# Attention and expert routing in one kernel: queries centred by a matrix product, first expert tiles taken from four groups and started inside the last routing

**Profile.** One profiled execution on the slowest core, in us unless ns is written; L12 is line 12 of the kernel. 1 busy time (PEld: TensorE's weight loads), 2 busy tenths in 40 slices (PEclk: granted clock), 3 DMA queues, 4 the chain that ended last, 5 costly groups with the idle time before them and its releaser, 6 DMA issues. The chain is left out here.

```text
span 149.4 us, 4109 instructions
## 1 busy us (share of the span) xinstructions
PE 129.0 (86%) x1080; PEld 118.7 (79%) x1085; DVE 119.1 (80%) x549; ACT 110.1 (74%) x381; POOL 92.2 (62%) x126
## 2 busy tenths in 40 slices
PE   0998799979879889515999999999999999999991
PEld 0365587878869877414999999999999999999980
DVE  0579878999998889969998999888788788788620
ACT  3364877989789574344688888888888888888760
POOL 7348883388787777776822785555555555555563
PEclk9999999999999999955799999999999999999998
DMA  4899999997111111115431332222222222200010
GB/s 120 187 411 402 421 440 431 424 371 170 58 41 37 58 56 55 60 55 124 114 80 54 77 92 87 74 57 76 68 62 68 68 72 65 73 35 18 35 32 0
DMA packets 12150, 19.54 MB, mean 131 GB/s; under 512 B 2241, under 2 KB 8900, under 8 KB 11616
## 3 DMA queue, kind: packets, MB, share of 16 engines
q1 hardware_dynamic: 9392, 14.72, 29.4%
q0 software_dynamic: 2304, 4.37, 8.6%
q10 hardware_dynamic: 432, 0.20, 0.7%
HBM read 14.36 MB, written 5.37 MB: 132 GB/s over the span
## 5 line engine op out<-in xcount | busy, mean ns | idle before, releaser
L475 POOL DMA_INDIRECT out<-ob,oidx x39 | 39.5, 1013 | 33.4 <-DVE ob L913 31.6
L616 ACT ACTIVATE act<-bank,w1s 128x128 f32<-128x128 f32 x156 | 44.5, 369 | 10.5 <-PE bank L1200 10.3
L1200 PE MATMUL bank<-htt,w1s 128*128 128x128 f32 x312 | 42.7, 281 | 0.0
L1213 PE MATMUL bank<-w2s,act 128*128 128x128 f32 x312 | 41.3, 275 | 0.3 <-ACT act L616 0.3
L1200 PEld LDWEIGHTS bank<-htt,w1s 128*128 128x128 f32 x312 | 39.3, 198 | 0.3 <-ACT htt L607 0.3
L433 POOL DMA_INDIRECT table<-rows,slot x32 | 32.4, 1012 | 11.0 <-issue 10.2
L1213 PEld LDWEIGHTS bank<-w2s,act 128*128 128x128 f32 x312 | 38.0, 192 | 0.5 <-ACT act L616 0.5
L895 DVE COPY w1s<-w 128x516 f32 x39 | 18.1, 465 | 9.6 <-ACT act L616 8.3
L600 ACT ACTIVATE hln<-hx 128x128 f32<-128x128 f32 x39 | 19.7, 507 | 1.7 <-DMA hx<-table 1.7
L899 DVE COPY w2s<-w 128x512 f32 x39 | 19.1, 489 | 0.0
L913 DVE SCALAR_TENSOR_TENSOR ob<-bank,gp,xz 128x128 f32<-128x128 f32 x39 | 13.2, 339 | 4.2 <-PE bank L1213 4.2
(11 more groups left out here) (142 smaller groups left out, 203.2 us busy)
## 6 DMA issues: line engine op xcount, KB each, us to landing
hx<-table SPq DMA_DIRECT2D x39, 67.0 KB, 2.1
w<-in_w SPq DMA_DIRECT2D x1, 2064.0 KB, 18.4
w<-in_w SPq DMA_DIRECT2D x1, 2048.0 KB, 22.6
xs<-in_x SPq DMA_DIRECT2D x3, 512.0 KB, 7.3
ct<-in_ctx_t SPq DMA_DIRECT2D x1, 1024.0 KB, 11.3
cn<-in_ctx_n SPq DMA_DIRECT2D x1, 1024.0 KB, 13.8
out<-ob,oidx POOLq DMA_INDIRECT x39, 2.3
table<-zrow SPq DMA_DIRECT2D x1, 536.0 KB, 27.3
```

What stands on the lines that cost most here:

```text
L475: nc.gpsimd.indirect_dma_start(out=out, out_offset=bass.IndirectOffsetOnAxis(ap=oidx[u][:, 0:1].bitcast(U32), axis=0), in_=ob[u][:, :], in ...
L616: last = nc.scalar.activation(act[u][:, cs], up_ps[u][:, cs], ACT.Gelu, bias=w1s[u][:, F + c:F + c + 1])
L1200: last = nc.tensor.matmul(up_ps[u][:, cs], w1s[u][:, cs], htt[u][:, :], start=True, stop=True)
L1213: last = nc.tensor.matmul(dn_ps[u][:, 0:D], act[u][:, cs], w2s[s % STEP][:, cs], start=(c == 0), stop=(c == FC - 1))
```

**Timings so far.**

| what | value |
|---|---|
| median of the runs | 151.29 us |
| the profiled execution | 151.26 us, span 149.4 us |
| busy: PE, DVE, ACT, POOL | 129.0, 119.1, 110.1, 92.2 us |
| first group's scores begin on PE | 8.85 us |
| residual sums of groups 0, 4, 5, 6, 7 begin on DVE | 17.19, 43.39, 49.51, 54.83, 60.33 us |
| last scatter of the first part begins on POOL | 73.69 us |
| DMA by slices of 3.7 us, from 7.5 to 33.6 us | 371 to 440 GB/s |
| granted PE clock | 0.74 from 60 to 66 us, 0.50 from 66 to 70, 0.61 from 70 to 74, 1.00 in the stretches listed before and from 74 to 130 us |

**Task.**

```python
# x, ctx: (32, 128, 128); mask True = masked out
q = layernorm(x)
s = einsum('bqd,bkd->bqk', q, ctx) / sqrt(128)
s = where(mask, -1e9, s)
a = einsum('bqk,bkd->bqd', softmax(s), ctx)
x = x + tanh(g_xattn) * (einsum('bdl,ol->bdo', a.swapaxes(-1, -2), W_merge) + b_merge)
h = layernorm(x)                       # 4096 tokens
logits = h @ Wr                        # 8 experts
e = argmax(logits); p = max(softmax(logits))
y = gelu(h @ W1[e] + b1[e]) @ W2[e] + b2[e]      # 128 -> 512 -> 128
out = x + tanh(g_ffn) * p * y
```

**Patch.** The queries are no longer normed. A second copy of x, with the features on the partitions, is loaded, and one product with the matrix I - 1/128 takes the mean off; one over the deviation becomes the scale of the softmax's exponential, and the row maximum is multiplied by it. The merge weights of groups 1 to 5 are scaled by ScalarE, in four instructions, where VectorE did it in one. GA is 4, so the first set is 9 tiles and the second 30. SyncE reads the starts of up to six tiles at once. The first two tiles' norms, the first two transposes and the first up products stand inside the last iteration of the first part, the first tile's weights are staged one iteration earlier, and the order of loads and calls changes with it.

```diff
-GA = 5
+GA = 4
...
+ACT_WEIGHTS = (1, 2, 3, 4, 5)
...
+            load_in("qt", 0)
             load_x(0)
-            load_x(1)
             load_in("ct", 0)
             sp.dma_start(wm_wr_sb[:, :], wm_wr).then_inc(small_in, 16)
+            load_in("qt", 1)
+            load_x(1)
+            for what, i in [("cn", 0), ("ct", 1), ("qt", 2)]:
+                load_in(what, i)
             load_x(2)
-            load_in("cn", 0)
-            load_in("ct", 1)
+            for what, i in [("cn", 1), ("mask", 2), ("ct", 2), ("cn", 2), ("qt", 3)]:
+                load_in(what, i)
             load_x(3)
-            for what, i in [("cn", 1), ("mask", 2), ("ct", 2), ("cn", 2)]:
-                load_in(what, i)
+            load_in("mask", 3)
+            load_in("ct", 3)
             load_x(4)
-            for what, i in [("mask", 3), ("ct", 3), ("cn", 3)]:
-                load_in(what, i)
+            load_in("cn", 3)
...
-            def start_of(s):
-                starts, t = (st_ai, s) if s < NA else (st_i, s - NA)
-                return sp.value_load(starts[0:1, t:t + 1], min_val=0, max_val=E * REGION - P)
-
-            def load(s, start):
+            starts = []
+
+            def load_starts(s):
+
+                row = (st_ai[0:1, s:min(s + STEP, NA)] if s < NA else st_i[0:1, s - NA:min(s - NA + STEP, NB)])
+                _, values = nc.values_load_multi_w_load_instructions(
+                    row, engines=(mybir.EngineType.SP,), min_val=0, max_val=E * REGION - P,
+                    skip_runtime_bounds_check_because="starts are sums of counts of rows within the table")
+                starts[:] = values
+
+            def load(s):
                 if s >= STEP:
 
                     sp.wait_ge(staged, s - (STEP - 1))
                     sp.wait_ge(normed_t, s - (STEP - 1))
-                sp.dma_start(hx[s % STEP][:, :], table[bass.ds(start, P), :]).then_inc(tile_in[s % STEP], 16)
+                sp.dma_start(hx[s % STEP][:, :],
+                             table[bass.ds(starts[row_of(s)[1]], P), :]).then_inc(tile_in[s % STEP], 16)
 
             sp.wait_ge(tables_a, 1)
-            starts = [start_of(s) for s in range(UN)]
-            sp.wait_ge(zero_out, 16)
-            sp.wait_ge(row_out_a, 16 * GA * G)
             for s in range(NA):
-                load(s, starts[s] if s < UN else start_of(s))
+                if row_of(s)[1] == 0:
+                    load_starts(s)
+                if s == 0:
+                    sp.wait_ge(zero_out, 16)
+                    sp.wait_ge(row_out_a, 16 * GA * G)
+                load(s)
             sp.wait_ge(tables_b, 1)
-            sp.wait_ge(row_out_b, 16 * (B - GA * G))
             for s in range(NA, TILES):
-                load(s, start_of(s))
+                if row_of(s)[1] == 0:
+                    load_starts(s)
+                if s == NA:
+                    sp.wait_ge(row_out_b, 16 * (B - GA * G))
+                load(s)
...
-            nc.gpsimd.memset(ident[:, :], 0.0)
+            nc.gpsimd.memset(ones_b[:, :], 1.0).then_inc(ones_up, 1)
+            nc.gpsimd.memset(center[:, :], -1.0 / D)
...
-            for m in (ident, ident_b):
-                nc.gpsimd.affine_select(out=m[:, :], in_=m[:, :], compare_op=ALU.not_equal, fill=1.0,
-                                        base=0, pattern=[[-1, P]], channel_multiplier=1)
+            for m, fill in ((center, 1.0 - 1.0 / D), (ident_b, 1.0), (ident, 1.0)):
+                nc.gpsimd.affine_select(out=m[:, :], in_=m[:, :], compare_op=ALU.not_equal, fill=fill,
+                                        base=0, pattern=[[-1, P]], channel_multiplier=1).then_inc(ident_up, 1)
...
+            rstd_q(1)
             rstd_q(2)
-            rstd_q(3)
             mask_bias(2)
             mask_bias(3)
             first_indirect()
+            rstd_q(3)
             mask_bias(4)
             mask_bias(5)
             rstd_q(4)
-            mask_bias(6)
-            mask_bias(7)
-            rstd_q(5)
             for g in range(NG):
                 scatter(g)
+                if g < 3:
+                    rstd_q(5 + g)
                 if g < 2:
-                    rstd_q(6 + g)
+                    mask_bias(6 + g)
...
             def softmax_exp(g):
-                sc.wait_ge(max_up, g + 1)
+                sc.wait_ge(shift_up, g + 1)
                 if g >= 2:
                     sc.wait_ge(mixed, g - 1)
                 for j in range(G):
                     js = slice(S * j, S * j + S)
                     last = nc.scalar.activation(prob[:, g % 2, js], s_ps[g % 2][:, js], ACT.Exp,
-                                                bias=nmax[:, g % 2, j:j + 1],
+                                                bias=shift[:, g % 2, j:j + 1], scale=r1[:, G * g + j:G * g + j + 1],
                                                 accum_out=rsum[:, g % 2, j:j + 1])
                 last.then_inc(exp_up, 1)
...
+            def merge_weights(g):
+
+                sc.wait_ge(rinv_up, g + 1)
+                if g >= 2:
+                    sc.wait_ge(mixed, g - 1)
+                for j in range(G):
+                    js = slice(S * j, S * j + S)
+                    last = nc.scalar.activation(wms[:, g % 2, js], wmg[:, :], ACT.Copy, scale=rinv[:, g % 2, j:j + 1])
+                last.then_inc(merge_w, 1)
...
+            q_copy(0)
+            sc.wait_ge(gates_in, 16)
+            nc.scalar.activation(exp_2g[:, :], gates, ACT.Exp, scale=2.0).then_inc(exp_2g_up, 1)
+            sc.wait_ge(ident_up, 3)
+            rstd_first()
+            q_copy(1)
+            softmax_exp(0)
+            mix_copy(0)
+            q_copy(2)
+            softmax_exp(1)
+            merge_weights(1)
+
+            for i in range(2, NG + 2):
+                x1_copy(i - 2)
+                if i < NG + 1:
+                    mix_copy(i - 1)
+                rstd_h(i - 2)
+                if i + 1 < NG:
+                    q_copy(i + 1)
+                if i < NG:
+                    softmax_exp(i)
+                if i in ACT_WEIGHTS:
+                    merge_weights(i)
+                if i == NG + 1:
+                    norm_tile(0)
+                    norm_tile(1)
+                    turn_copy(0)
+                route_exp(i - 2)
+
+
+            nc.scalar.preload_act_table_set("gelu_and_others")
...
-            def shift_q(g):
-
-                bs = slice(G * g, G * g + G)
-                if g < 2:
-                    dve.wait_ge(rstd0, g + 1)
-                else:
-                    dve.wait_ge(rstd1, g - 1)
-                nc.vector.scalar_tensor_tensor(nmr1[:, bs], ag1[:, bs, 0], -1.0, r1[:, bs], ALU.mult,
-                                               ALU.mult).then_inc(shift1, 1)
-
-            def norm_half(g):
-
-                for j in range(G // 2, G):
-                    b = G * g + j
-                    nc.vector.tensor_scalar(qn[:, g % 2, D * j:D * j + D], xs[:, b, :], ag1[:, b, 0:1], r1[:, b:b + 1],
-                                            ALU.subtract, ALU.mult).then_inc(normed0, 1)
...
+            def shift_scores(g):
+
+                if g == 0:
+                    dve.wait_ge(rstd0, 1)
+                else:
+                    dve.wait_ge(rstd1, g)
+                dve.wait_ge(max_up, g + 1)
+                nc.vector.tensor_tensor(shift[:, g % 2, :], nmax[:, g % 2, :], r1[:, G * g:G * g + G],
+                                        ALU.mult).then_inc(shift_up, 1)
...
                 one_hot(i - 2)
-                if i == NG + 1:
-                    dve.wait_ge(w_in, 48)
-                    dve.wait_ge(tables_a, 1)
-                    load_experts(e_ai[0:1, 0, 0:STEP])
-                    stage_weights(0)
                 if i < NG + 1:
                     residual(i - 1)
                 if i < NG:
                     invert_sums(i)
                 select_rank(i - 2)
-                if i < NG:
+                if i < NG and i not in ACT_WEIGHTS:
                     merge_weights(i)
                 if i + 2 < NG:
-                    shift_q(i + 2)
-                if i + 3 < NG:
-                    stats_q(i + 3)
-                    aggregate_q(i + 3)
+                    stats_q(i + 2)
+                    aggregate_q(i + 2)
...
-                    tiles_taken()
+                if i == NG:
+                    dve.wait_ge(w_in, 48)
+                    dve.wait_ge(tables_a, 1)
+                    load_experts(e_ai[0:1, 0, 0:STEP])
+                    stage_weights(0)
...
-            def turn_q(g):
+            def center_q(g):
+                pe.wait_ge(qt_in[load_of(g)], 16)
+                if g == 0:
+                    pe.wait_ge(ident_up, 1)
                 if g >= 1:
                     pe.wait_ge(q_up, g)
-                for j in range(G):
-                    if g >= 2:
-                        pe.wait_ge(normed1, G * (g - 1) + j + 1)
-                    elif j < G // 2:
```

(215 more changed lines are left out.)

62 lines of the change are left out of this document (5 added, 57 removed).

**Outcome.** Slower: a run takes 8.9% more time than it did.

The changed kernel takes 165.54 us (four runs, 164.35 to 167.29) against 151.65 us of the kernel before on the same chip: a ratio of 1.089, 95% interval 1.083 to 1.095. It is slower by 9%.

A forecast was written before the change was run, and what follows sets the result against it. The prediction took call order in the first part's loop and PE's wait between the parts as deciding, with tiles then keeping PE full: 151.3 - 4.2 (handover) - 1.4 (loop) - 0.6 (start) = 145.1 us, between 141.5 and 149.

The forecast's parts named there:

- The loop would gain 1.4 us: Loop of the first part: 0.2 us a group gained over seven groups, 1.4 us in all.
- The weights on ScalarE make the chain 1 us longer, and slack eats part of it: Loop, between softmax and mix: ScalarE's four copies take some 1.7 us where VectorE took 0.69.
- the chain: Loop: weights, mix, merge, residual in sequence, forecast to get 1 us longer, part of it eating slack.
- ScalarE stays even: Loop: ScalarE drops four norms, two of which take 0.88 us, and takes on four copies of the same size.
- The clock: PE has half its clock from 66 to 70 us; in the slow case its fall in waits cancels the handover's gain.
- the slow case: Five groups each 1 us longer, second x loads costing 2 us, handover giving nothing: 158 us; slower had chance 0.05.
- The handover would gain 4.2 us: Between the parts: first gelu near 67.5 instead of 72.14, 4.6 us, less 0.4 for VectorE's table work.
- The start would gain 0.6 us: Start of the first part: the first group's scores wait for their keys, third in the queue; 0.6 us counted.

**Why the prediction was wrong.**

The kernel was forecast to fall from 151.3 to 145.1 us and rose to 165.5, a ratio of 1.089 (1.083 to 1.095). The main cause is one place in ScalarE's order: the changed loop copies the next group's queries before this group's exponentials. With these two calls swapped back, and nothing else undone, the kernel took 153.3 us, level with before within its noise (ratio 1.001, 0.988 to 1.013), and the loop was 13.9 of its 15.0 lost us shorter.

- **The loop would gain 1.4 us.** This step failed; the loop lost 15.0 us (58.18 against 43.14 from the first residual sum to the last). The forecast added up the work of each engine, found it even or less, and that was so: VectorE and ScalarE are busy 3.5 and 2.6 us less than before. But the order makes a ring of steps that can't overlap: exponentials, reciprocal, weights, mix, copy, merge, centring product, query copy, exponentials. It measures 7.90 us at full clock, where the loop before took 6.1 to 6.3 us for most groups. The query copy has no need of the exponentials, nor they of it; it waits for a product that PE has behind the merge, and holds up what stands behind it on ScalarE. Ahead of the change it stood behind the exponentials. PE's order changed too, as the centring product stands behind the merge and the turns that it replaces stood ahead of it; whether that order alone mended would open the ring was not tried. Nor did the 1.4 us come once the ring was open: with the two calls swapped back the loop took 44.3 us against 43.1, its first five groups 1.7 us less than before and its last two 2.8 us more. Part of these 2.8 us may be the clock, at half from 58 us there; with the weights of the first groups back on VectorE as well, and the clock full until 70 us, the last two groups took 1.3 us more than before. What lengthens them stays open.
- **The weights on ScalarE make the chain 1 us longer, and slack eats part of it.** The chain was named, and its size put somewhat high: the copies take 1.28 us and not the 1.7 estimated, against 0.69, so 0.6 us more. But the chain was left open at its end, at the residual sum; that it closes over the query copy was not seen. With the weights back on VectorE and the order as changed, the kernel took 159.9 us; with the order mended as well, 152.6, not measurably better than with the order alone.
- **ScalarE stays even.** In all it was busy 2.6 us less. But a cost was left out: its exponentials got longer, from 366 to 461 ns, with a scale per row beside the bias. That is 0.38 us a group inside the ring. "ScalarE: Activation LUTs" of the Trainium skill (What ACT_TABLE_LOAD costs) gives about 93 ns for each operand of one value per partition; the 95 ns measured here agree.
- **The clock.** The forecast had the clock as a gain, or as something the slow case would lose at the handover. It fell to half twice inside the loop, as PE waited in the ring. With products of constants put in PE's waits the clock stayed at 1.00 there and the loop took 54.3 us: by these traces 3.8 us are the clock's, 11.2 the ring's (the shortest runs of the two kernels are 5.2 us apart, so the clock's part may be somewhat larger). "TensorE: Matmul & The Clock Gate" of the Trainium skill (What's actually happening) says that the throttled rate is the default and activity lifts it; the kernel with its waits filled agrees, at 1.00 where the other had 0.57 and 0.51.
- **The handover would gain 4.2 us.** This step failed. Counted from the last residual sum the first gelu does come earlier, by 3.9 us in the changed kernel and by 4.4 us in the kernel before with the handover alone, where 4.6 were forecast. But VectorE has the last routing, the counts, the second table and the copies of weights to do one after the other, and the up products of tiles 1, 5 and 6 start only behind its copies; the gelu of tile 1 comes 4.3 us behind that of tile 0, and by tile 6 the changed kernel has lost 4.8 us again, so that it is 0.9 us worse than before. Part of that is PE at half clock: VectorE waited 2.2 us for the last group's ranks, which PE computes behind the up products of tile 0. Put alone into the kernel before, the handover took it to 150.5 us, ratio 0.996 (0.992 to 1.000): some 0.5 us where 4.2 were forecast. There VectorE copies the weights of tile 6 0.7 us earlier than before, and the gelu of tile 6 comes 1.0 us earlier. That VectorE is the limit is read from these times; no kernel in which it has less to do was run, and staging the second tile's weights early as well gained nothing (151.2 us). The failed premise is that the tiles keep PE full from the first one on; that was read from the kernel before, where the first tile starts so late that VectorE's copies are still 0.55 us ahead of PE at tile 6.
- **The start would gain 0.6 us.** It gained 0.8 us: the residual sum of group 0 came at 16.43 us and not 17.19.
- **The slow case.** It was put at 158 us with a chance of 0.05, by the chain, the second copy of x and the clock. The result lies 7.5 us beyond it. Two of its three parts came true: the groups of the loop got longer, though by the ring and not by the 1 us of the chain alone, and the clock fell in PE's waits and the handover gave nothing. The loads of the second copy cost nothing that shows in the first part's start: PE waited 0.4 us for them in all, VectorE waited 6.5 us for x where it had waited 4.6, and the first residual sum still came 0.8 us earlier.

**What to carry to other kernels.**

Before forecasting a reordered loop, follow its dependences once around and back to where they started, with each engine's own order as an edge: a call that waits for another engine holds up all that is behind it, and the sum of the steps on the closed ring, not the busiest engine, is the floor of the iteration. In the profile this ring showed as less busy time on VectorE and ScalarE, and as each engine waiting long for the next. And an earlier first tile is worth only what the engine that feeds the next tiles can follow: look at how far ahead of the use that engine is over the next tiles, and not at the first alone.

**What the runs showed of the hardware.**

- An exponential of 128x128 from PSUM took 366 ns with a bias per row and 461 ns with a bias and a scale per row.
- Turning four 128x128 float32 blocks took PE 0.63 us; one float32 product of 512 columns in their place takes 1.02 us at full clock, though it needs no norm first.
- The granted clock fell to about half in two stretches of the loop (0.57 and 0.51) behind stretches in which PE had waited 0.8 to 1.6 us ahead of each mix and had been busy for 76% and 70% of the time; with those waits filled by products of constants it stayed at 1.00.
